# Attention projections: two items finished first, stores and fetches interleaved, the dense matmul burst moved ahead of the wait for q

## Chip, cores and metric

The kernel runs on one core of one Trainium2 chip. The metric is the device time of one execution in microseconds. Before the change the median of 3 runs is 794.84 us (794.73 to 795.61).

## What is computed

A sequence of four post-norm blocks on 2 x 1024 tokens of width 128: a state-space block, a mixture of 64 experts, an attention block, and a top-1 mixture of 8 experts, each followed by a layer norm. The change lies in the attention block, which holds two layers, one global and one local:

```python
def global_latent_attn(x, wq, w_kv_down, w_k_up, w_v_up, wo):
    q = split_heads(x @ wq, H)
    latent = x @ w_kv_down
    k = split_heads(latent @ w_k_up, KVH)
    v = split_heads(latent @ w_v_up, KVH)
    q, k = (rope(q, BASE_G), rope(k, BASE_G))
    q, k = (qk_norm(q), qk_norm(k))
    k, v = (repeat_kv(k), repeat_kv(v))
    return merge_heads(sdpa(q, k, v, causal)) @ wo

def local_gqa_attn(x, wq, wk, wv, wo):
    q = split_heads(x @ wq, H)
    k = split_heads(x @ wk, KVH)
    v = split_heads(x @ wv, KVH)
    q, k = (rope(q, BASE_L), rope(k, BASE_L))
    q, k = (qk_norm(q), qk_norm(k))
    mask = (diff >= 0) & (diff < WIN)
    return merge_heads(sdpa(q, k, v, mask)) @ wo

x = x + global_latent_attn(rmsnorm(x, norm1_w), ...)
x = x + local_gqa_attn(rmsnorm(x, norm2_w), ...)
```

There are 16 query heads of 8 channels on 4 key heads; the rotation is rope, and qk_norm divides by the root mean square of a head.

## The kernel before

The program is written by hand, engine by engine: each engine has a list of instructions in program order, and semaphores join them. No scheduler moves anything. For each attention layer (n = 0 global, n = 1 local) there is a stage of projections (pe_proj, act_proj, dve_proj, pool_parts, the first half of sp_attn) and then a core (pe_core, act_core, dve_core).

**The projections** work on five items of 128 x 512: item 0 is k of all tokens, items 1 to 4 are q of the four chunks of 512 tokens. Each item passes through these steps:

- TensorE projects it into a pair of PSUM banks (project, L1111 for k and L1114 for q). item_banks gives the pairs: item 0 banks 4 and 5, items 1 and 3 banks 2 and 3, items 2 and 4 banks 0 and 1. From item 3 on a project waits until the item two before has left its banks (rot_ready).
- VectorE rotates it (rotate: L1196, L1197 read the banks, L1198 adds in SBUF) and signals rot_ready.
- ScalarE squares it (squares, L1158), TensorE takes the mean over each head (mean_square, L1122), ScalarE makes a first guess of the reciprocal root and squares it (L1176, L1178; gs_ready).
- VectorE refines the guess and scales the item (finish: L308, L309, L1206), and signals item_normed (normed9 in the code).
- ScalarE copies the item in reduced precision, the high part (high_part, L1166), GpSimd subtracts it from the item, the low part (pool_parts, L1030; parts_ready).
- SyncE stores both parts to HBM (send, L1051) and fetches them back in the layout of the core: k by fetch_k (L1061, one for each of two batches), q by fetch_q (L1069, one for each chunk), four DMAs each. There are three buffers of parts.

Between mean squares TensorE also makes the values (values_in, L1133) in three portions. On VectorE the order is rotate 0, 1, then in turn a rotation two items ahead and a finish; on ScalarE squares, guesses and high parts alternate likewise:

```python
rotate(0)
rotate(1)
for i in range(NIT):
    if i + 2 < NIT:
        rotate(i + 2)
    finish(i)
```

On SyncE each send ends by waiting until its two stores have landed, and the fetch follows: k stored, k fetched for batch 0, then for each chunk stored and fetched, with k of batch 1 behind chunk 1.

**The core** goes through units of scores (L1281 and L1285), exp (L1337) and values (L1304). The first scores wait for k_in, q_in0 and for parts_ready of all five items, since the ring of exp results lies over the items. Before the first scores of the local core TensorE runs 16 dense bf16 matmuls into banks 0 to 3 (L1273), a burst whose results nothing reads; it stands behind the waits for k_in and q_in0 and ahead of the one for parts_ready.

Of the kernel before, what the change touches and what calls it, by code (L numbers as in the profile page):

```python
# [165 lines left out]
def build(nc, dram, out):  # L166
    f32, f32r, bf16 = mybir.dt.float32, mybir.dt.float32r, mybir.dt.bfloat16
    i32, u32 = mybir.dt.int32, mybir.dt.uint32
    ALU, ACT, AX = mybir.AluOpType, mybir.ActivationFunctionType, mybir.AxisListType
# [9 lines left out]
    with stack:  # L179
# [11 lines left out]
        eps = sb("eps", [128, 3])  # L191
# [840 lines left out]
        def sent(j):  # L1032

            return 32 * (j // 3 + 1)
# [4 lines left out]
        def sp_attn(sp, n):  # L1039
# [6 lines left out]
            def send(i):  # L1046
                j = NIT * n + i
                there = k_dram[n] if i == 0 else q_dram[n][:, :, tok(i - 1)]
                for a, ready in enumerate((high_ready, parts_ready)):
                    sp.wait_ge(ready, j + 1)  # L1050
                    sp.dma_start(there[a], part_halves[j % 3][a].bitcast(f32)).then_inc(parts_out[j % 3], 16)  # L1051
                sp.wait_ge(parts_out[j % 3], sent(j))

            def fetch_k(b):

                if n == 1 and b == 0:
                    sp.wait_ge(pads, PADS)
                for g in range(4):
                    there = k_dram[n][g // 2].rearrange("(b c r) t -> b r c t", b=B, c=2)[b]
                    here = k_raw[n][g::4, b, :] if n == 0 else k_raw[n][g::4, b, WIN:WIN + L]  # L1060
                    sp.dma_start(here.rearrange("r (c t) -> r c t", c=2), there).then_inc(k_in[b], 16)  # L1061

            def fetch_q(c):

                if n == 1 and c == 0:
                    sp.wait_ge(scores_ready, 2 * UG)
                for g in range(4):
# [1 line left out]
                    sp.dma_start(q_raw[g::4, c // 2, :, c % 2 * CH:c % 2 * CH + CH], there).then_inc(q_in[c], 16)  # L1069

            send(0)
            fetch_k(0)
            for i in range(1, NIT):
                send(i)
                fetch_q(i - 1)
                if i == 2:
                    fetch_k(1)
            for c in range(NCH):
                G = NCH * n + c
                s = G % 2  # L1080
# [66 lines left out]
        def act_proj(act, n):  # L1147
# [12 lines left out]
            def high_part(i):  # L1160
# [4 lines left out]
                    act.wait_ge(parts_out[j % 3], sent(j - 3))  # L1165
                act.activation(part_halves[j % 3][0], rot[i], ACT.Copy).then_inc(high_ready, 1)  # L1166

            squares(0)
            squares(1)
            for i in range(NIT + 1):  # L1170
                if i < NIT:
                    j = NIT * n + i
                    act.wait_ge(ms_ready, j + 1)
                    if i >= 2:
                        act.wait_ge(normed9, j - 1)
                    link(act, act.activation(rgs[i % 2], bank[6 + i % 2][:, :], ACT.Abs_reciprocal_sqrt,  # L1176
                                             bias=eps[:, 1:2]))
                    act.activation(rtm[i % 2], rgs[i % 2], ACT.Square).then_inc(gs_ready, 1)  # L1178
                if i >= 1:
                    high_part(i - 1)  # L1180
                if i + 2 < NIT:
                    squares(i + 2)

        def dve_proj(dve, n):
            if n == 1:
# [21 lines left out]

            rotate(0)
            rotate(1)
            for i in range(NIT):  # L1210
                if i + 2 < NIT:
                    rotate(i + 2)
                finish(i)
            dve.wait_ge(v_ready, 3 * (n + 1))
            dve.wait_ge(pads, PADS)
# [42 lines left out]
        def pe_core(pe, n):  # L1258
# [3 lines left out]
            def scores(u, hp):  # L1262
# [5 lines left out]
                        pe.wait_ge(k_in[b], 64 * (n + 1))  # L1268
                    pe.wait_ge(q_in[o // per_chunk[n]], 64 * (n + 1))
                if u == 0:  # L1270
                    if n == 1 and hp == 0:
                        for k in range(16):
                            pe.matmul(bank[k % 4][:, :], band_b[:, :], spread(ident_b[:, :], 1, 4), start=True, stop=True)  # L1273
                    pe.wait_ge(parts_ready, NIT * (n + 1))
                else:
                    pe.wait_ge(exp_done, 2 * (base_u[n] + u) + hp - 1)
# [31 lines left out]
            def outputs(c):  # L1308
# [3 lines left out]
                    pe.wait_ge(resid_ready, NCH * (2 + n) + c - 1)  # L1312
                pe.matmul(bank[6 + G % 2][:, :], wo[:, :], o_rows[G % 2], start=True, stop=True).then_inc(wo_ready, 1)

            scores(0, 0)
            scores(0, 1)
            for u in range(len(U) + D_OUT):
# [413 lines left out]
```

## Time and profile before

| | us |
|---|---|
| median of 3 runs | 794.84 |
| profiled execution, own time | 793.35 |
| its span, first to last instruction | 791.5 |
| TensorE busy in the span | 613.3 (77%) |
| VectorE busy | 508.0 (64%) |
| ScalarE busy | 414.3 (52%) |
| GpSimd busy | 135.2 (17%) |

The shares of busy time are means over stages with different limits. The two stages of projections lie at about 326 to 363 us and 542 to 579 us of the span. The chain of waits, followed back from the last instruction, says in each what released the next step; the timeline gives start and duration of each instruction.

### The profile page before, as it was taken

How to read it: one execution, taken by the hardware profiler on the slowest of the kernel's cores; microseconds unless marked ns; L12 is line 12 of the kernel's file. 1: busy time of each engine (PE TensorE's matmuls, PEld its weight loads, DVE VectorE, ACT ScalarE, POOL GpSimd, SP SyncE). 2: the span in 40 equal slices, each digit the busy share in tenths (PEclk: the TensorE clock that was granted, in tenths of full speed). 3: DMA queues.
4: the chain of work that ended last, by engine and by line, in shares of the span. 5: the costliest groups of instructions: out<-in, count | busy, mean ns of one | idle time of the engine just before them, and what ended most of it. 6: DMA issues, size and time to landing. Idle time of an engine off the chain costs nothing.

```text
span 791.5 us, 12075 instructions
## 1 busy us (share of the span) xinstructions
PE 613.3 (77%) x4620; PEld 346.5 (44%) x4620; DVE 508.0 (64%) x972; ACT 414.3 (52%) x576; POOL 135.2 (17%) x142
## 2 busy tenths in 40 slices
PE   3987997767999997785999899835599947049990
PEld 1446783546887784241222222211333315037770
DVE  8999999797887687685351752246914656105675
ACT  4721111454777777447999999832556616013340
POOL 0100000583100003021000000002300000642654
PEclk9998988769999999785999999958899967569995
DMA  5008003000000005026400000000463100262531
GB/s 187 0 6 162 3 5 120 0 1 0 1 2 0 1 2 241 20 80 206 140 1 1 28 27 1 1 27 0 158 188 97 38 27 0 67 201 80 163 111 33
DMA packets 32425, 48.01 MB, mean 61 GB/s; under 512 B 13479, under 2 KB 18537, under 8 KB 31561
## 3 DMA queue, kind: packets, MB, share of 16 engines
q1 hardware_dynamic: 28737, 36.35, 14.7%
q0 software_dynamic: 3632, 10.90, 4.1%
q8 instruction: 37, 0.61, 0.3%
q14 instruction: 19, 0.16, 0.1%
HBM read 34.70 MB, written 10.34 MB: 57 GB/s over the span
## 4 chain that ended last, share of the span: by engine, by line
PE 48%; DVE 29%; issue 7%; ACT 7%; DMA 3%; POOL 3%; SPq 2%; POOLq 0%; ACTq 0%; DVEq 0%
PE banks L1304 7%; PE banks L1285 6%; ACT work L1337 4%; PE banks L237 4%; PE banks L238 4%; PE banks L239 4%; PE banks L1467 4%; DVE work L309 3%; PE banks L1477 3%; PE banks L1281 2%; DVE work L308 2%; PE banks L814 2%; POOL x_sorted L1556 2%; SPq L1086 2%; PE banks L279 2%
## 5 line engine op out<-in xcount | busy, mean ns | idle before, releaser
L1337 ACT ACTIVATE work<-banks 128x1024 f32<-128x1024 f32 (+2 forms) x192 | 173.4, 953 | 36.0 <-PE banks L1285 34.7
L1285 PE MATMUL banks<-half 32*128 32x512 f32 (+2 forms) x384 | 89.2, 488 | 14.7 <-POOL half L1030 6.7
L1304 PE MATMUL banks<-work,arena 128*32 128x512 f32 (+2 forms) x768 | 97.2, 579 | 2.8 <-DVE work L1374 2.3
L1285 PEld LDWEIGHTS banks<-half 32*128 32x128 f32 x384 | 35.6, 186 | 111.0 <-ACT work L1337 83.6
L1374 DVE TENSOR_TENSOR work<-work,cst 128x1024 f32<-128x1024 f32 x32 | 38.2, 1222 | 65.7 <-ACT work L1337 65.7
L891 ACT ACTIVATE arena<-banks,w_m_b 128x512 f32<-128x512 f32 x80 | 55.2, 690 | 43.5 <-PE banks L239 43.4
L237 PE MATMUL banks<-half 128*128 128x512 f32 x160 | 67.1, 420 | 3.5 <-ACT half L895 2.0
L238 PE MATMUL banks<-half 128*128 128x512 f32 x160 | 64.5, 403 | 0.0
L239 PE MATMUL banks<-half 128*128 128x512 f32 x160 | 64.5, 403 | 0.0
L952 DVE TENSOR_TENSOR arena<-arena,banks 128x512 f32<-128x512 f32 x64 | 44.0, 687 | 24.7 <-ACT arena L891 23.7
L1347 DVE COPY arena<-banks 128x512 f32<-128x512 f32 (+2 forms) x40 | 23.3, 584 | 49.1 <-PE banks L1304 49.1
L875 DVE TENSOR_TENSOR half<-arena,half 128x512 fp32r<-128x512 f32 x74 | 52.5, 715 | 3.6 <-ACT half L901 2.2
L1615 DVE SCALAR_TENSOR_TENSOR arena<-banks,arena 128x128 f32<-128x128 f32 x30 | 9.1, 346 | 54.7 <-PE banks L1487 39.6
L1516 ACT ACTIVATE arena<-banks 128x256 f32<-128x256 f32 x15 | 5.8, 384 | 69.9 <-PE banks L1455 69.9
L901 ACT ACTIVATE half<-arena 128x512 fp32r<-128x512 f32 x64 | 39.8, 623 | 0.2 <-DVE arena L952 0.2
L405 PE MATMUL banks<-xn,arena 128*128 128x512 f32 x64 | 30.0, 632 | 12.7 <-DVE arena L605 12.7
L1356 DVE RECIPROCAL arena<-arena 128x128 f32<-128x128 f32 x32 | 30.2, 945 | 11.2 <-DMA arena<-arena 11.2
L237 PEld LDWEIGHTS banks<-half 128*128 128x128 f32 x160 | 31.5, 197 | 13.5 <-issue 3.5
L1467 PE MATMUL banks<-arena 128*128 128x256 f32 x120 | 31.1, 406 | 6.2 <-ACT arena L1516 6.2
L546 ACT ACTIVATE work<-banks 128x512 f32<-128x512 f32 x8 | 4.8, 597 | 58.6 <-PE banks L456 58.6
L1565 POOL DMA_INDIRECT out<-arena x30 | 29.2, 975 | 35.0 <-DVE arena L1647 28.3
L1019 POOL TENSOR_TENSOR X<-X,work 128x512 f32<-128x512 f32 x4 | 5.1, 1266 | 175.9 <-DVE xn L323 175.9
(270 smaller groups left out, 1188.9 us busy)
## 6 DMA issues: line engine op xcount, KB each, us to landing
half<-q_parts SPq DMA_DIRECT2D x32, 256.0 KB, 3.8
q_parts<-half SPq DMA_DIRECT2D x16, 256.0 KB, 4.2
arena<-arena SPq DMA_DIRECT2D x64, 64.0 KB, 2.1
arena<-in_rope SPq DMA_DIRECT2D x2, 1536.0 KB, 8.0
half<-k_parts SPq DMA_DIRECT2D x16, 128.0 KB, 2.9
x_sorted<-in_empty SPq DMA_DIRECT2D x1, 1950.0 KB, 13.9
arena<-x_sorted SPq DMA_DIRECT2D x15, 130.0 KB, 3.8
w_m_w<-in_m_w SPq DMA_DIRECT2D x1, 1280.0 KB
```

The source lines that it names most:

```text
L237: pe.matmul(o, wh, xh, start=start, stop=False)
L238: pe.matmul(o, wh, xl, start=False, stop=False)
L239: return pe.matmul(o, wl, xh, start=False, stop=stop)
L875: eng.tensor_tensor(low, (hidw if kb < KB1 else hid)[n % 3], high.bitcast(f32), SUB)\
L891: ins = act.activation(hid[n % 3], bank[n % 3][:, :], ACT.Silu, bias=b1)
L901: act.activation(h_halves[m % 3][0], hidw[m % 3], ACT.Copy).then_inc(high_done, 1)
L952: dve.tensor_tensor(hidw[n % 3], hid[n % 3], bank[3 + before[n] % 3][:, :], MUL).then_inc(scaled, 1)
L1285: ins = pe.matmul(bank[kv][:, 0:4 * w].rearrange("p (h q) -> p h q", h=4), k_rows[n][r, b, k0:k0 + 128], q_rows[r, b, :, q0:q0 + w], start ...
L1304: ins = pe.matmul(bank[4 + o % 2][32 * kv:32 * kv + 32, 0:4 * w], vt[n][:, tile, kv, :], p[:, kv % 2 * CH:kv % 2 * CH + 4 * w], start=(kt ...
L1337: act.activation(p, two[hp][:, :, 0:4 * w], ACT.Exp, scale=HD ** -0.5).then_inc(exp_done, 1)
L1374: dve.tensor_tensor(v, v, causal, MUL).then_inc(masked, 1)
L1467: ins = pe.matmul(bank[2 + 2 * (j % 2) + k // 2][:, SL * (k % 2):SL * (k % 2) + SL], w_slice[j % NW][:, 128 * k:128 * k + 128], xt[j % 2], ...
```

## The change

On VectorE items 0 and 1 are finished before rotation 2, and rotations 2, 3 and 4 then come in a row ahead of finishes 2, 3 and 4. On ScalarE the guesses and high parts of items 0 and 1 come ahead of the square of item 2, and the guess of an item is split from its high part. On SyncE a send no longer waits for its own stores: the waits go to the fetches (stored), and the parts of q's first chunk are stored ahead of the fetch of k. The later stores and fetches are interleaved by hand. The burst goes from inside the first scores to the start of the local core, where it waits for all five rotations only.

```diff
@@ -1049,10 +1049,14 @@
                 for a, ready in enumerate((high_ready, parts_ready)):
                     sp.wait_ge(ready, j + 1)
                     sp.dma_start(there[a], part_halves[j % 3][a].bitcast(f32)).then_inc(parts_out[j % 3], 16)
+
+            def stored(i):
+                j = NIT * n + i
                 sp.wait_ge(parts_out[j % 3], sent(j))
 
             def fetch_k(b):
-
+                if b == 0:
+                    stored(0)
                 if n == 1 and b == 0:
                     sp.wait_ge(pads, PADS)
                 for g in range(4):
@@ -1061,7 +1065,7 @@
                     sp.dma_start(here.rearrange("r (c t) -> r c t", c=2), there).then_inc(k_in[b], 16)
 
             def fetch_q(c):
-
+                stored(c + 1)
                 if n == 1 and c == 0:
                     sp.wait_ge(scores_ready, 2 * UG)
                 for g in range(4):
@@ -1069,12 +1073,16 @@
                     sp.dma_start(q_raw[g::4, c // 2, :, c % 2 * CH:c % 2 * CH + CH], there).then_inc(q_in[c], 16)
 
             send(0)
+            send(1)
             fetch_k(0)
-            for i in range(1, NIT):
-                send(i)
-                fetch_q(i - 1)
-                if i == 2:
-                    fetch_k(1)
+            fetch_q(0)
+            send(2)
+            send(3)
+            fetch_q(1)
+            send(4)
+            fetch_k(1)
+            fetch_q(2)
+            fetch_q(3)
             for c in range(NCH):
                 G = NCH * n + c
                 s = G % 2
@@ -1165,21 +1173,30 @@
                     act.wait_ge(parts_out[j % 3], sent(j - 3))
                 act.activation(part_halves[j % 3][0], rot[i], ACT.Copy).then_inc(high_ready, 1)
 
+            def guesses(i):
+                j = NIT * n + i
+                act.wait_ge(ms_ready, j + 1)
+                if i >= 2:
+                    act.wait_ge(normed9, j - 1)
+                link(act, act.activation(rgs[i % 2], bank[6 + i % 2][:, :], ACT.Abs_reciprocal_sqrt,
+                                         bias=eps[:, 1:2]))
+                act.activation(rtm[i % 2], rgs[i % 2], ACT.Square).then_inc(gs_ready, 1)
+
             squares(0)
             squares(1)
-            for i in range(NIT + 1):
-                if i < NIT:
-                    j = NIT * n + i
-                    act.wait_ge(ms_ready, j + 1)
-                    if i >= 2:
-                        act.wait_ge(normed9, j - 1)
-                    link(act, act.activation(rgs[i % 2], bank[6 + i % 2][:, :], ACT.Abs_reciprocal_sqrt,
-                                             bias=eps[:, 1:2]))
-                    act.activation(rtm[i % 2], rgs[i % 2], ACT.Square).then_inc(gs_ready, 1)
-                if i >= 1:
-                    high_part(i - 1)
-                if i + 2 < NIT:
-                    squares(i + 2)
+            guesses(0)
+            guesses(1)
+            high_part(0)
+            high_part(1)
+            squares(2)
+            guesses(2)
+            squares(3)
+            guesses(3)
+            squares(4)
+            high_part(2)
+            guesses(4)
+            high_part(3)
+            high_part(4)
 
         def dve_proj(dve, n):
             if n == 1:
@@ -1207,9 +1224,12 @@
 
             rotate(0)
             rotate(1)
-            for i in range(NIT):
-                if i + 2 < NIT:
-                    rotate(i + 2)
+            finish(0)
+            finish(1)
+            rotate(2)
+            rotate(3)
+            rotate(4)
+            for i in range(2, NIT):
                 finish(i)
             dve.wait_ge(v_ready, 3 * (n + 1))
             dve.wait_ge(pads, PADS)
@@ -1268,9 +1288,6 @@
                         pe.wait_ge(k_in[b], 64 * (n + 1))
                     pe.wait_ge(q_in[o // per_chunk[n]], 64 * (n + 1))
                 if u == 0:
-                    if n == 1 and hp == 0:
-                        for k in range(16):
-                            pe.matmul(bank[k % 4][:, :], band_b[:, :], spread(ident_b[:, :], 1, 4), start=True, stop=True)
                     pe.wait_ge(parts_ready, NIT * (n + 1))
                 else:
                     pe.wait_ge(exp_done, 2 * (base_u[n] + u) + hp - 1)
@@ -1312,6 +1329,10 @@
                     pe.wait_ge(resid_ready, NCH * (2 + n) + c - 1)
                 pe.matmul(bank[6 + G % 2][:, :], wo[:, :], o_rows[G % 2], start=True, stop=True).then_inc(wo_ready, 1)
 
+            if n == 1:
+                pe.wait_ge(rot_ready, NIT * (n + 1))
+                for k in range(16):
+                    pe.matmul(bank[k % 4][:, :], band_b[:, :], spread(ident_b[:, :], 1, 4), start=True, stop=True)
             scores(0, 0)
             scores(0, 1)
             for u in range(len(U) + D_OUT):
```

VectorE in the local layer's projections, before: from the last operation of rotation 1 to the first of rotation 3. banks0 to banks3 are pairs of PSUM banks (banks0 the pair of items 2 and 4, banks1 of items 1 and 3, banks3 that of the mean squares), work is SBUF.

```order
L1198 TENSOR_TENSOR work<-work 128x512 [waits vector_step]
L1196 TENSOR_TENSOR work<-banks0,arena 128x512 [waits parts_ready,pr_ready]
L1197 TENSOR_TENSOR work<-banks0,arena 128x512 [waits vector_step]
L1198 TENSOR_TENSOR work<-work 128x512 [waits vector_step]
L308 SCALAR_TENSOR_TENSOR work<-banks3,work 128x512 [waits gs_ready]
L309 SCALAR_TENSOR_TENSOR work<-work 128x512 [waits vector_step]
L1206 SCALAR_TENSOR_TENSOR work<-work 128x512 [waits vector_step]
L1196 TENSOR_TENSOR work<-banks1,arena 128x512 [waits parts_ready,pr_ready]
```

And now, from the same operation of rotation 1 to rotation 2:

```order
L1215 TENSOR_TENSOR work<-work 128x512 [waits vector_step]
L308 SCALAR_TENSOR_TENSOR work<-banks3,work 128x512 [waits gs_ready]
L309 SCALAR_TENSOR_TENSOR work<-work 128x512 [waits vector_step]
L1223 SCALAR_TENSOR_TENSOR work<-work 128x512 [waits vector_step]
L308 SCALAR_TENSOR_TENSOR work<-banks3,work 128x512 [waits gs_ready]
L309 SCALAR_TENSOR_TENSOR work<-work 128x512 [waits vector_step]
L1223 SCALAR_TENSOR_TENSOR work<-work 128x512 [waits vector_step]
L1213 TENSOR_TENSOR work<-banks0,arena 128x512 [waits parts_ready,pr_ready]
L1214 TENSOR_TENSOR work<-banks0,arena 128x512 [waits vector_step]
L1215 TENSOR_TENSOR work<-work 128x512 [waits vector_step]
```

Finish 0 and finish 1 (the rows that wait for gs_ready) now stand ahead of rotation 2 (the rows that read banks0); before, rotation 2 stood ahead of finish 0 and finish 1 behind rotation 3.

TensorE, from the values ahead of the last mean square of the local layer to its first scores, before:

```order
L1133 MATMUL banks<-w_l_kv,xn 128x32 x6
L1122 MATMUL banks<-work,cst 128x512 [waits item_normed,rsq_ready]
L1273 MATMUL banks<-ident_b,band_b 128x512 [waits q_in0,k_in0]
L1273 MATMUL banks<-ident_b,band_b 128x512 x15
L1281 MATMUL banks<-ident_b,band_b 128x344 [waits parts_ready]
L1281 MATMUL banks<-ident_b,band_b 128x344
L1285 MATMUL banks<-half 128x344 x2
```

And now:

```order
L1141 MATMUL banks<-w_l_kv,xn 128x32 x6
L1130 MATMUL banks<-work,cst 128x512 [waits item_normed,rsq_ready]
L1335 MATMUL banks<-ident_b,band_b 128x512 [waits rot_ready]
L1335 MATMUL banks<-ident_b,band_b 128x512 x15
L1298 MATMUL banks<-ident_b,band_b 128x344 [waits parts_ready,q_in0,k_in0]
L1298 MATMUL banks<-ident_b,band_b 128x344
L1302 MATMUL banks<-half 128x344 x2
```

The burst kept its place in the row, and its waits went: it now waits for the rotations, and the first scores for k_in0 and q_in0.

SyncE in the local layer, from the store of k to the store of the second chunk of q, before:

```order
L1051 DMA k_parts<-half 128x512 [waits high_ready]
L1051 DMA k_parts<-half 128x512 [waits parts_ready]
L1061 DMA half<-k_parts 32x2x512 [waits pads,parts_out2]
L1061 DMA half<-k_parts 32x2x512 x3
L1051 DMA q_parts<-half 128x512 [waits high_ready]
L1051 DMA q_parts<-half 128x512 [waits parts_ready]
L1069 DMA half<-q_parts 32x4x512 [waits scores_ready,parts_out0]
L1069 DMA half<-q_parts 32x4x512 x3
L1051 DMA q_parts<-half 128x512 [waits high_ready]
```

And now:

```order
L1051 DMA k_parts<-half 128x512 [waits high_ready]
L1051 DMA k_parts<-half 128x512 [waits parts_ready]
L1051 DMA q_parts<-half 128x512 [waits high_ready]
L1051 DMA q_parts<-half 128x512 [waits parts_ready]
L1065 DMA half<-k_parts 32x2x512 [waits pads,parts_out2]
L1065 DMA half<-k_parts 32x2x512 x3
L1073 DMA half<-q_parts 32x4x512 [waits scores_ready,parts_out0]
L1073 DMA half<-q_parts 32x4x512 x3
L1051 DMA q_parts<-half 128x512 [waits high_ready]
```

The two stores of q's first chunk moved ahead of the fetch of k, and with them the wait for the low part of item 1.

## Rows read from the trace of the kernel before

**Rows 1.** Chain of waits, global layer: start us, us, what.

```profile
361.43 1.27 POOL half L1030
...
362.83 0.85 PE banks L1285 x4
```

**Rows 2.** Chain of waits, local layer.

```profile
563.58 3.12 DMA q_parts<-half
...
568.64 4.87 DMA half<-q_parts
573.65 5.28 PE banks L1273 x16
578.93 0.29 PE banks L1281 x2
...
582.90 0.72 PE banks L1304 x8
...
585.12 0.72 PE banks L1304 x8
```

**Rows 3.** Timeline, global projections: start us, us, engine, line, what, count, idle before.

```profile
334.24 3.36 PE L1114 MATMUL banks<-xn,w_g_q 128*128 128x512 f32 x4
...
340.57 0.69 DVE L1196 TENSOR_TENSOR work<-banks,arena 128x512 f32<-128x512 f32 x1 [0.80 <-PE banks L1114]
...
341.04 0.63 ACT L1178 ACTIVATE work<-work 128x512 f32<-128x512 f32 x1
...
342.63 0.68 DVE L308 SCALAR_TENSOR_TENSOR work<-banks,work 128x512 f32<-128x512 f32 x1
...
344.91 1.10 PE L1122 MATMUL banks<-work,cst 128*128 128x512 f32 x2
...
346.12 1.20 DVE L1198 TENSOR_TENSOR work<-work 128x512 f32<-128x512 f32 x1
...
349.29 0.68 DVE L1196 TENSOR_TENSOR work<-banks,arena 128x512 f32<-128x512 f32 x1
...
354.12 2.04 PE L1122 MATMUL banks<-work,cst 128*128 128x512 f32 x2 [2.50 <-DVE work L1206]
...
354.72 1.71 POOL L1030 TENSOR_TENSOR half<-work,half 128x512 fp32r<-128x512 f32 x1 [3.34 <-ACT half L1166]
...
358.31 1.65 DVE L309 SCALAR_TENSOR_TENSOR work<-work 128x512 f32<-128x512 f32 x1
```

**Rows 4.** Timeline, local projections.

```profile
551.75 0.63 ACT L1178 ACTIVATE work<-work 128x512 f32<-128x512 f32 x1
...
556.36 1.10 PE L1122 MATMUL banks<-work,cst 128*128 128x512 f32 x2
...
557.29 1.88 PE L1114 MATMUL banks<-xn,w_l_q 128*128 128x512 f32 x4
...
560.73 0.68 DVE L1196 TENSOR_TENSOR work<-banks,arena 128x512 f32<-128x512 f32 x1
...
572.16 1.27 POOL L1030 TENSOR_TENSOR half<-work,half 128x512 fp32r<-128x512 f32 x1 [1.29 <-ACT half L1166]
...
574.79 3.02 SPq L1069 DMA_DIRECT2D half<-q_parts  x4
```

**Rows 5.** Stretches: us, busy of PE, PEld, DVE, ACT, POOL, PEclk, DMA, GB/s.

```profile
352.00:356.00 4.00, 1.88 (x2) 0.50 (x2) 3.86 (x6) 2.43 (x4) 1.28 (x1) 0.50 0.50 181
563.00:566.00 3.00, 0.74 (x4) 0.50 (x4) 2.93 (x5) 2.37 (x4) 0.00 (x0) 1.00 0.83 270
569.00:572.00 3.00, 0.00 (x0) 0.00 (x0) 2.93 (x4) 0.64 (x2) 1.70 (x1) 0.50 0.84 272
575.00:578.00 3.00, 3.00 (x11) 1.13 (x10) 0.00 (x0) 0.00 (x0) 0.00 (x0) 0.66 0.61 128
```

**Rows 6.** Chain of waits, whole span: value matmuls of the global core.

```profile
370.04 1.86 PE banks L1304 x8
...
375.05 1.00 PE banks L1304 x8
```

## Prediction

> **What bounds it now.** I read the chain of waits first, for the two stretches that the change touches: the projections and the start of the core, of the global layer and of the local one. In the global stage the chain ends with GpSimd's low part of item 4 (361.43 us), and the first scores follow at 362.83 [rows 1]. So the wait that ends last there is parts_ready, all five items. In the local stage the chain runs over the store of q's first chunk (563.58), its fetch (568.64 plus 4.87), the sixteen dense matmuls (573.65, 5.28 us), and only then the scores at 578.93 [rows 2]. But the low part of item 4 ends there at 572.16 + 1.27 = 573.43 [rows 4]: fetch and parts arrive together, and the burst stands behind both.
>
> Next I read the timeline, because rotations and finishes are one serial list on VectorE. Three operations of some 0.69 us, a rotation or a finish, take 2.06 us until the next one may start (340.57 to 342.63 [rows 3]). An operation on SBUF alone that meets GpSimd's low part stretches: a rotation's add to 1.20 (346.12), a finish's operation to 1.65 (358.31), and the low part from 1.27 to 1.71 (354.72) [rows 1, 3]. And the projection of item 4 writes the two banks of item 2, so it waits for rotation 2, besides standing behind mean square 2 on TensorE.
>
> **Global stage, step by step.** Guess 0 ends at 341.04 + 0.63, so finish 0 can start at 341.70, where it now waits behind rotation 2 until 342.63 [rows 3]. That 0.9 us is all that is won. Finish 1 starts 2.05 later, at 343.75. Finish 0 is through at 343.85; ScalarE's high part (0.63 like the operation at 341.04, with 0.08 to hand over, an estimate) releases GpSimd at 344.58, inside finish 1: the low part takes 1.71, and the last operation of finish 1, started at 345.2, ends after 1.65, at 346.84. Rotation 2 thus starts at 346.76 instead of 340.57, 6.2 us late. Its add meets the low part of item 1 (1.20) and ends at 349.4. ScalarE's square takes 0.68, so mean square 2 starts at 350.1 instead of 344.91 [rows 3]: 5.2 late.
>
> TensorE then has had no work since 344.91 at the latest, when the value matmuls ahead of mean square 2 were done. How its clock stands after such a pause of 5 us the trace does not show at this place. The ends are a mean square of 1.10 us (344.91) or 2.04 (354.12), and a projection of 1.88 or 3.36 [rows 3, 4]. I take the long ones, by the nearest row: at 354.12 TensorE had idled 2.50 us, and the granted clock of that stretch is 0.50 [rows 3, 5]. Then item 4 is projected from 352.1 to 355.4, and rotation 4 starts at 355.6 instead of 349.29 [rows 3]: 6.3 late. VectorE, done with rotation 3 at 351.4, idles for 4 us ahead of it. With the short ones all of it is 2.5 us less.
>
> Behind rotation 4 something comes back, since guess 2 is long done: rotation 4 (2.06), finish 2 (2.05), finishes 3 and 4 (about 3.05 each, both met by a low part), high part 0.71, low part 1.27 and 0.13 to TensorE. That is 12.3 us, to 367.9, where 349.29 to 362.83 is 13.5 now [rows 1, 3]. Net **+5.1 us**, bounds +2.5 and +7.5 (the upper if the half clock also doubles the value matmuls and mean squares 3 and 4, which finish 4 waits for).
>
> **Local stage.** The same sum with its own rows. Guess 0 ends at 551.75 + 0.63, finish 0 starts at 552.41, finish 1 at 554.46, its last operation ends at 557.55 behind the low part of item 0, rotation 2 ends at 560.1, and mean square 2 starts at 560.8 instead of 556.36: 4.4 late, all of it a pause of TensorE [rows 4]. With the long mean square and projection, project 4 ends near 566.1 and rotation 4 starts at 566.3 instead of 560.73 [rows 4], 5.6 late; 12.3 us later, at **578.6**, parts_ready is full. It is now at 573.43 + 0.13. With the short ones it is 576.2.
>
> The burst waits for rotation 4 alone, but stands behind mean square 4. That follows rotation 4 (done at 568.4), guess 3 and a square on ScalarE, and ends near 571. The burst runs from there to 575 or 576, beside the tail of finishes. So 5.28 us leave the path [rows 2], and 5.0 come back: the scores start at 578.6 instead of 578.8, **−0.2 us**, bounds −2.5 and +0.6.
>
> The SP queue does what the change says. The low part of item 1 is out at 559.6, its store lands by 563 (3.12), the fetch of q is issued behind the fetch of k until 565.5 and lands by 570.5 (4.87 for the last) [rows 2]: 8 us before it is wanted. I cost the edits on SP at nothing. Their cover is the late parts_ready; were it gone, q's fetch would bind at 570.5. The fetch of chunk 1, issued at 574.79 now [rows 4], would come some 2 us later; the local core takes 2.2 us a unit (582.90 to 585.12 [rows 2]) and comes to chunk 1 after six units, past 591, so nothing waits. On ScalarE the high parts of items 3 and 4 also wait for the stores of items 0 and 1, long landed.
>
> **The clock at the start of the local core.** Now the burst touches the scores. After the change TensorE pauses for 2.5 to 4 us between them. The clock was still 1.00 in 563 to 566, with TensorE nearly idle, and 0.50 in 569 to 572 [rows 5]; it was 0.50 at 354.12 after 2.50. I take a cold start. Price: the burst got the clock back 3.4 us after it began (0.66 on the mean of 575 to 578 is 1.0 us at full clock, from 577.0 [rows 2, 5]); the value matmuls take 1.86 us at half and 1.00 at full clock [rows 6], so 3.4 us of cold work do 1.8 us of warm work: **+1.6**. Bounds: 0, and 4.2 if it lasts as in the global core, which started at 362.83 and was still at 1.86 at 370.04 [rows 1, 6].
>
> The Trainium skill (TensorE: Matmul & The Clock Gate, section HAM oscillation — how this bites in real kernels) has the rule that speaks against this move: dense work followed by a wait falls back to the half clock, and the next work starts cold. By that rule the burst is spent for nothing, as in my sum; if the clock outlived the pause, the sum would be 1.6 lower.
>
> **Sum.** +5.1 − 0.2 + 1.6 = +6.5. On the profiled execution (793.35 us, span 791.5) that is 799.9; the median of the runs shown, 794.84, is 1.5 higher, and I predict against it: **801.3 us**. A measurement of this kernel can tell about 0.2%, 1.6 us, from no change.
>
> **Rivals.**
> 1. *Faster: the reordering costs nothing.* VectorE has the same thirty operations. If rotation 4 of the local layer started by 560.73 as now, parts_ready would be full at 573.6 and the scores would start there, 5.2 us sooner, with nothing lost in the global stage: 789.6. It turns at 578.8, the start of the scores now. For it: TensorE is idle for much of the last 10 us of the stage [rows 5], and fetch and burst really leave the path. Against it: item 4 has the banks of item 2, so rotation 2 behind two finishes pushes project 4. Chance 0.07.
> 2. *The clock stays full.* With mean squares of 1.10 and projections of 1.88 in both stages, and a warm core, it is +2.5 and −2.5: 794.8, no change. For it: 1.00 in 563 to 566. Against it: 0.50 at 354.12 [rows 5]. Chance 0.13.
> 3. *A long cold start.* The local core's small matmuls bring the clock back as late as the global core's: +4.2 instead of +1.6, with the local parts at their upper bound (+0.6): 5.1 + 0.6 + 4.2, so 804.7. Chance 0.18.
>
> That the change does not do what it says is excluded for the order, which stands as written; that q's first chunk comes sooner is part of the forecast and buys nothing.
>
> **Numbers.** The forecast has 0.62. The range leaves out rival 1 and most of rival 2: 796.6 to 804.7. Faster by over 0.2%: rival 1 and a little of rival 2, 0.09. Within 0.2%: the rest of rival 2 and the low end of the forecast, 0.12. Slower: 0.79.
>
> **What would show it.** Right: in the global stage rotation 2 starts near 346.8, VectorE idles some 4 us ahead of rotation 4 until TensorE's projection, and the first scores come at 367 to 369. In the local stage the burst ends ahead of the last low part, parts_ready and no fetch ends the wait for the first scores, and from the stage's start to them it is about as long as before. The granted clock is 0.50 in the first 3 us of the local core. Wrong: rotation 4 no later than now, the first local scores released by a fetch, or a shift of the global core under 2 us.

## The result, and the profile after

| | us |
|---|---|
| after, median of 4 runs | 841.51 (840.41 to 845.49) |
| before, median of 4 runs | 795.23 (794.73 to 798.63) |
| ratio, with its 95% interval | 1.058 [1.0552, 1.0607] |
| profiled execution after, and its span | 840.41, 838.5 |

The change makes the kernel 5.8% slower. The sign and the order of the steps were as predicted; the size was not: 801.3 us was predicted, 804.7 at most. In three kernels of the experiments the executions fall into two groups, some 25 to 46 us apart and told apart by the mean granted clock; their ratio is that of the faster group, and how many fell into the other stands beside it.

I read the chain of waits first, as before (start us, us, what). Line numbers have moved: of after, the scores are L1298 and L1302, the values L1321, the burst L1335. Cold and warm stand for a granted clock of 0.50, the lower of the two levels (1.2 GHz), and of 1.00, the upper (2.4 GHz).

```profile
367.29 1.27 POOL half L1030
...
368.70 0.85 PE banks L1302 x4
...
548.29 3.64 PE banks L1119 x16
...
582.79 1.28 POOL half L1030
584.08 0.14 issue
584.21 0.73 PE banks L1298 x2
...
590.60 1.31 PE banks L1321 x8
...
594.43 1.31 PE banks L1321 x8
```

The first global scores start at 368.70 instead of 362.83 [rows 1]: +5.87. In the local stage fetch and burst are gone from the chain, the last low part stands there in their place, and the first scores start 35.92 us after the stage does (584.21 − 548.29). Before, the stage started at 542.41 in the chain of waits, and the scores stood at 578.76 in the timeline: 36.35.

```profile
542.41 2.74 PE banks L1111 x9
...
578.76 0.46 PE L1281 MATMUL banks<-ident_b,band_b 86*128 86x344 bf16 x2
```

So the local stage gives back 0.43. But then a unit of the local core takes 3.83 us (590.60 to 594.43), where it took 2.22 [rows 2].

Next the timeline of after, both stages (columns as in [rows 3]).

```profile
346.66 0.68 DVE L1213 TENSOR_TENSOR work<-banks,arena 128x512 f32<-128x512 f32 x1
...
350.01 2.08 PE L1130 MATMUL banks<-work,cst 128*128 128x512 f32 x2 [5.30 <-ACT work L1166]
351.87 3.62 PE L1122 MATMUL banks<-xn,w_g_q 128*128 128x512 f32 x4
...
355.53 0.69 DVE L1213 TENSOR_TENSOR work<-banks,arena 128x512 f32<-128x512 f32 x1 [4.19 <-PE banks L1122]
...
363.45 0.69 DVE L308 SCALAR_TENSOR_TENSOR work<-banks,work 128x512 f32<-128x512 f32 x1 [0.73 <-ACT work L1183]
...
567.11 2.08 PE L1130 MATMUL banks<-work,cst 128*128 128x512 f32 x2 [4.75 <-ACT work L1166]
...
571.64 0.69 DVE L1213 TENSOR_TENSOR work<-banks,arena 128x512 f32<-128x512 f32 x1 [3.19 <-PE banks L1122]
...
577.39 3.62 PE L1335 MATMUL banks<-ident_b,band_b 128*128 128x512 bf16 x16
...
584.21 0.73 PE L1298 MATMUL banks<-ident_b,band_b 86*128 86x344 bf16 x2 [3.21 <-POOL half L1030]
...
590.53 1.38 PE L1321 MATMUL banks<-work,arena 128*32 128x344 f32 x8
...
677.05 2.47 PE L1321 MATMUL banks<-work,arena 128*32 128x336 f32 x16
```

Rotation 2 starts at 346.66 (340.57 before), mean square 2 after a pause of TensorE of 5.30 us, project 4 is through at 355.49, and VectorE idles 4.19 us ahead of rotation 4: the global rows stand in the order of the prediction. In the local stage the burst runs from 577.39 to 581.01, off the path. The scores wait for GpSimd alone, after TensorE has idled 3.21 us.

The stretches show what the scores then meet. Columns as in [rows 5]; after, from the burst to the end of the local core:

```profile
577.40:581.00 3.60, 3.60 (x17) 1.46 (x15) 3.53 (x4) 1.95 (x3) 2.31 (x2) 1.00 0.53 200
581.00:584.20 3.20, 0.01 (x1) 0.02 (x1) 2.50 (x3) 1.91 (x2) 1.78 (x2) 0.99 0.46 124
584.20:678.50 94.30, 94.29 (x384) 26.16 (x388) 24.23 (x45) 35.48 (x48) 0.00 (x0) 0.50 0.19 61
```

And the kernel before, the local core, with the last values from its timeline:

```profile
578.70:632.60 53.90, 53.73 (x374) 18.52 (x371) 23.14 (x43) 34.78 (x47) 0.00 (x0) 1.00 0.34 109
```

```profile
632.60 1.67 PE L1304 MATMUL banks<-work,arena 128*32 128x336 f32 x16
```

The clock is still full in the pause (0.99), falls to half as the scores begin, and stays there for all of the core. TensorE is counted busy 94.29 of 94.30 us, and still the clock does not rise. Before, the same 24 units (two exps a unit) took 53.90 at 1.00, up to the last values.

The sum closes: +5.87 at the global scores, −0.43 in the local stage, 95.31 − 55.51 = +39.80 in the local core (584.21 to 679.52 after, 578.76 to 634.27 before, from its first scores to the end of its last values), and +1.75 in what follows (838.5 − 679.52 = 158.98 against 791.5 − 634.27 = 157.23). That is 47.0, the difference of the spans.

### The profile page after: what moved, and what is told of

Read it like the earlier page. It is cut to its first block, busy times and chain, and to the rows that moved or that the text cites. A ratio compares the mean times of both kernels' runs of the same rounds, so it can differ in the third digit from the quotient of the medians.

```text
span 838.5 us, 12075 instructions
## 1 busy us (share of the span) xinstructions
PE 658.0 (78%) x4620; PEld 355.5 (42%) x4620; DVE 509.1 (61%) x972; ACT 414.4 (49%) x576; POOL 133.9 (16%) x142
## 3 DMA queue, kind: packets, MB, share of 16 engines
q1 hardware_dynamic: 28737, 36.35, 13.7%
## 4 chain that ended last, share of the span: by engine, by line
PE 51%; DVE 28%; issue 7%; ACT 7%; POOL 3%; DMA 2%; SPq 1%; POOLq 0%; ACTq 0%; DVEq 0%
PE banks L1321 8%; PE banks L1302 7%; PE banks L237 4%; PE banks L238 4%; PE banks L239 4%; PE banks L1298 4%; ACT work L1358 4%; PE banks L1488 4%; DVE work L309 3%; PE banks L1498 2%; DVE work L308 2%; PE banks L814 2%; POOL x_sorted L1577 2%; SPq L1094 1%; PE banks L279 1%
## 5 line engine op out<-in xcount | busy, mean ns | idle before, releaser
L1321 PE MATMUL banks<-work,arena 128*32 128x512 f32 (+2 forms) x768 | 111.3, 659 | 2.5 <-DVE work L1395 2.2
L1302 PE MATMUL banks<-half 32*128 32x512 f32 (+2 forms) x384 | 100.4, 547 | 14.3 <-POOL half L1030 6.7
L1302 PEld LDWEIGHTS banks<-half 32*128 32x128 f32 x384 | 40.5, 211 | 123.8 <-ACT work L1358 83.3
L1298 PE MATMUL banks<-ident_b,band_b 86*128 86x344 bf16 (+1 forms) x96 | 36.0, 479 | 3.2 <-POOL half L1030 3.2
L1566 POOL DMA_INDIRECT arena<-in_experts,arena x15 | 14.7, 981 | 148.8 <-DVE arena L1618 134.5
L1488 PE MATMUL banks<-arena 128*128 128x256 f32 x120 | 32.2, 417 | 6.1 <-ACT arena L1537 6.1
L1377 DVE RECIPROCAL arena<-arena 128x128 f32<-128x128 f32 x32 | 30.2, 944 | 10.1 <-DMA arena<-arena 10.1
```

Source lines behind the costliest of these rows:

```text
L1298: pe.matmul(bank[kv][:, 0:4 * w].rearrange("p (h q) -> p h q", h=4), band_b[0:w, :], spread(ident_b[0:w, 0:w], 1, 4), start=True, stop=False)
L1302: ins = pe.matmul(bank[kv][:, 0:4 * w].rearrange("p (h q) -> p h q", h=4), k_rows[n][r, b, k0:k0 + 128], q_rows[r, b, :, q0:q0 + w], start ...
L1321: ins = pe.matmul(bank[4 + o % 2][32 * kv:32 * kv + 32, 0:4 * w], vt[n][:, tile, kv, :], p[:, kv % 2 * CH:kv % 2 * CH + 4 * w], start=(kt ...
L1488: ins = pe.matmul(bank[2 + 2 * (j % 2) + k // 2][:, SL * (k % 2):SL * (k % 2) + SL], w_slice[j % NW][:, 128 * k:128 * k + 128], xt[j % 2], ...
```

## Experiments

The theory after the result: the pause between burst and scores lets the clock fall, and the matmuls of the local core cannot raise it again. The rivals: something else slows the local core (the bunched stores and fetches, or the parts that come in another order); or the core does raise the clock, only later; or the burst was never what raised it.

**The burst put back behind the waits**, all else as in after.

```diff
                     pe.wait_ge(parts_ready, NIT * (n + 1))
+                    if n == 1 and hp == 0:
+                        for k in range(16):
+                            pe.matmul(bank[k % 4][:, :], band_b[:, :], spread(ident_b[:, :], 1, 4), start=True, stop=True)
...
-            if n == 1:
-                pe.wait_ge(rot_ready, NIT * (n + 1))
-                for k in range(16):
-                    pe.matmul(bank[k % 4][:, :], band_b[:, :], spread(ident_b[:, :], 1, 4), start=True, stop=True)
             scores(0, 0)
```

> The changed kernel with the burst put back behind the waits for k, q and all parts, directly ahead of the local scores. Theory (the long local core is the half clock alone, because the core's own matmuls hold a clock but cannot raise it, and the burst came too early): the global stage stays 5.9 us late, the local scores start 4.5 to 6 us later than in the kernel before counted from the stage's start, the core runs at 2.2 us a unit and the granted clock is 1.00 in it: about 806 us. Rival (the new order of stores and fetches, or the bunched parts, slow the core): the core stays at 3.8 us a unit and the time above 830 us.

Measured: 808.07 us (before 798.19 on the same chip), ratio 1.0124 [1.01, 1.0147]. Its stretches, from the pause to the core:

```profile
580.00:584.00 4.00, 0.00 (x0) 0.00 (x0) 3.51 (x4) 1.85 (x2) 2.71 (x2) 0.58 0.54 157
584.20:589.30 5.10, 5.05 (x17) 1.99 (x18) 0.00 (x0) 0.00 (x0) 0.00 (x0) 0.68 0.94 321
589.30:640.00 50.70, 50.53 (x353) 17.43 (x351) 20.97 (x38) 33.01 (x45) 0.00 (x0) 1.00 0.25 81
```

The burst starts cold after a pause, pays 5.18 us on the path, and the core behind it runs at 1.00. So the position of the burst carries the loss; the rest of the change, with the burst on the path, costs 9.9 us (808.07 − 798.19). My terms without the clock, +5.1 and −0.2, and the burst's 5.18 make 10.1. That the bunched stores or the order of the parts slow the core falls.

**Parts of the change alone**, three kernels beside it, each made from the kernel before: the burst moved; the stores and fetches moved; both. The moved burst:

```diff
-                    if n == 1 and hp == 0:
-                        for k in range(16):
-                            pe.matmul(bank[k % 4][:, :], band_b[:, :], spread(ident_b[:, :], 1, 4), start=True, stop=True)
...
+            if n == 1:
+                pe.wait_ge(rot_ready, NIT * (n + 1))
+                for k in range(16):
+                    pe.matmul(bank[k % 4][:, :], band_b[:, :], spread(ident_b[:, :], 1, 4), start=True, stop=True)
             scores(0, 0)
```

> The kernel before with the move of the burst alone; VectorE, ScalarE and SyncE keep their order. The burst starts behind the last mean square, near 567, and ends near 572; q lands at 573.6, so the pause is under 2 us. Theory (it is the length of the pause that decides): the clock outlives it, the scores start 5.1 us sooner, 790 us. Rival (any burst ahead of a wait is lost): the core runs at the half clock, 790 + 41 = 831 us.

Measured: 816.85 us, ratio 1.0254 [1.0208, 1.03]. This is between the two numbers that I had set against each other. The stretches:

```profile
568.40:573.80 5.40, 5.36 (x17) 1.90 (x15) 5.30 (x6) 2.33 (x4) 3.15 (x2) 0.68 0.50 151
573.80:575.80 2.00, 0.00 (x0) 0.00 (x0) 1.03 (x2) 1.53 (x2) 1.27 (x1) 1.00 0.90 323
575.80:578.50 2.70, 2.56 (x14) 1.02 (x14) 0.00 (x0) 1.62 (x3) 0.00 (x0) 1.00 0.14 47
580.00:632.00 52.00, 52.00 (x220) 13.90 (x220) 11.77 (x22) 19.96 (x27) 0.00 (x0) 0.50 0.31 107
638.00:650.00 12.00, 12.00 (x83) 4.14 (x82) 6.93 (x13) 8.09 (x11) 0.00 (x0) 1.00 0.11 40
```

The pause is 2.0 us, the scores start at full clock and run at it for at least 2.7 us, and only then it falls. It rises again near 637, behind the two output matmuls of a finished chunk:

```profile
632.65 2.07 PE L1310 MATMUL banks<-arena,w_l_o 128*128 128x512 f32 x2
...
635.79 1.38 PE L1301 MATMUL banks<-work,arena 128*32 128x344 f32 x8
637.10 0.46 PE L1278 MATMUL banks<-ident_b,band_b 84*128 84x336 bf16 x2
```

So the move of the burst alone loses the clock. And my theory fell in the form that the pause alone decides: here the clock outlives the pause and falls among the first scores. (The rows of the timeline show the rise by durations: the values at 635.79 still take 1.38, the scores at 637.10 take 0.46, where the cold ones of after take 0.73 to 0.75.)

The stores and fetches alone:

```diff
...
             send(0)
+            send(1)
             fetch_k(0)
-            for i in range(1, NIT):
-                send(i)
-                fetch_q(i - 1)
-                if i == 2:
-                    fetch_k(1)
+            fetch_q(0)
+            send(2)
+            send(3)
...
```

> The kernel before with the new order on SyncE alone; the burst is in its old place. The store of q's first chunk no longer runs beside the fetch of k and the fetch of q starts some 0.6 us sooner, so the burst and the scores do: 794.6 us, at least 793.5. Rival (the order on SyncE delays k or a later chunk): over 796 us.

Measured: 795.91 us, ratio 0.9985 [0.9966, 1.0003]: no change that can be told. In the profiled execution the burst starts at 572.86 instead of 573.65; but its local stage started sooner too (541.80, before 542.41), so the earlier fetch is worth 0.18 us of that. The burst takes 6.42 us instead of 5.28, cold for most of it, and uses up more than this gain. Both moves together:

> The kernel before with the burst moved and the new order on SyncE, VectorE and ScalarE as before. q lands up to 1 us sooner, the parts bind at 573.5. Theory: like the move alone, 790 us if the clock outlives the pause, 831 us if not; the order on SyncE is worth under 1 us.

Measured: 826.79 us, ratio 1.0357 [1.0335, 1.038]. The pause is 1.77 us, released by GpSimd; the clock falls near 578.7 and rises near 660, behind the second pair of output matmuls (656.43), the first (631.6) having passed without a rise. So when the clock comes back inside the core is not fixed: in these two kernels it follows a pair of output matmuls, the first or the second, and in after the pairs inside the core (from 642.8 on) brought no rise.

**A burst that reaches the scores.** After, with 32 dense matmuls instead of 16.

```diff
-                for k in range(16):
+                for k in range(32):
```

> The changed kernel with the burst in its new place, but 32 matmuls long instead of 16, so that it lasts from 577.4 until the parts are ready near 584.2. Theory (the pause behind the burst lets the clock fall, and the local core cannot raise it): no pause, granted clock 1.00 through the local core, units of 2.2 us; what is left over the kernel before is the late parts alone, +5.4 us, about 1.007 times before. Rival (the new place itself is at fault, or the reordered stores): still over 1.03.

Measured, 10 executions: eight at 798.19 to 804.20, two at 838.37 and 843.98. Ratio of the eight: 1.0039 [1.0019, 1.0059] (before 798.69). In the profiled one of the eight the first scores follow 0.2 us behind the last low part (587.08, and 585.60 + 1.27 = 586.87), so the bridge is nearly free, and the clock is 1.00 through the core. With the clock kept, the rest of the change costs 1.5 to 4.7 us. The mean granted clock of the two others is 0.835 and 0.824, of the eight 0.871 to 0.884: a burst that reaches the scores does not keep the clock each time.

The same on the kernel before, with the store order and the burst of the change but not its order on VectorE and ScalarE, and 26 dense matmuls:

```diff
...
+            if n == 1:
+                pe.wait_ge(rot_ready, NIT * (n + 1))
+                for k in range(26):
+                    pe.matmul(bank[k % 4][:, :], band_b[:, :], spread(ident_b[:, :], 1, 4), start=True, stop=True)
```

> The version that should beat both: the old order on VectorE and ScalarE, the new order on SyncE, and the burst ahead of the waits with 26 matmuls, so that it runs from 568 to 575, when the parts are ready. Theory: scores start some 4.5 to 5 us sooner than before and the core is at the full clock: 0.994 times before. Rival (a short pause is left, the clock falls on some executions): above 1.02.

Measured, 7 executions: five at 789.87 to 795.55, ratio 0.992 [0.99, 0.9941], and two at 820.36 and 833.15. The profiled one is of the latter: the scores follow the burst without a pause, and the clock falls near 581, with TensorE 1.91 of 2 us busy in each of the stretches 578 to 580 and 580 to 582.

**A burst in the middle of the core.** After, with 16 more dense matmuls at the seventh unit of the local core.

```diff
             for u in range(len(U) + D_OUT):
+                if n == 1 and u == 6:
+                    for k in range(16):
+                        pe.matmul(bank[6][:, :], band_b[:, :], spread(ident_b[:, :], 1, 4), start=True, stop=True)
```

> The changed kernel with 16 more dense matmuls into a free bank behind unit 6 of the local core. Theory (only the start is missing; once raised, the core's own matmuls hold the clock): units of 3.8 us up to the extra burst and of 2.2 us behind it, 17 units times 1.6 less 5 us for the burst, so some 22 us less than the changed kernel: about 1.03 times before. Rival (something else holds the clock down in this core): the clock stays 0.50 or falls back, and the time grows by the extra burst to over 1.06.

Measured: 819.27 us, ratio 1.024 [1.0218, 1.0261], 22 us less than after (841.51) in spite of 5.06 us of added work. Its burst starts at 611.40; the stretches on both sides of it:

```profile
586.00:612.00 26.00, 24.74 (x98) 7.10 (x99) 3.12 (x7) 11.17 (x15) 1.11 (x1) 0.52 0.54 164
616.00:640.00 24.00, 24.00 (x169) 8.30 (x166) 11.17 (x20) 14.60 (x20) 0.00 (x0) 1.00 0.13 45
```

The same scores and values run at 0.50 ahead of it and at 1.00 behind it, to the end of the core. Scores and values together hold a full clock and did not raise it; the dense matmuls raised it. This is the step that the prediction lacked.

**No burst.** The kernel before without its 16 dense matmuls, whose results nothing reads.

```diff
-                    if n == 1 and hp == 0:
-                        for k in range(16):
-                            pe.matmul(bank[k % 4][:, :], band_b[:, :], spread(ident_b[:, :], 1, 4), start=True, stop=True)
```

> The kernel before without any burst (the burst's results are read by nothing, so nothing is left out of the computation). Theory: the burst's 5.2 us leave the path and the local core runs at the half clock until an output matmul happens to raise it: 1.02 to 1.045 times before. Rival (the core's own small matmuls raise the clock within about 9 us, as in the global core; this was the upper bound of the prediction): 0.995 to 1.0 times before.

Measured: 830.86 us, ratio 1.0398 [1.0377, 1.0418]. The start of its core:

```profile
572.00:578.50 6.50, 0.00 (x0) 0.02 (x1) 5.15 (x6) 3.07 (x4) 3.20 (x3) 0.50 0.73 233
578.50:640.00 61.50, 61.49 (x246) 17.17 (x246) 12.49 (x23) 23.67 (x32) 0.00 (x0) 0.50 0.29 95
```

No pause behind a burst is needed for the loss: a core that starts cold stays so for 87 us. Only near 666 does the clock rise (0.91 on the mean of 666 to 668), behind the second pair of output matmuls (661.85) and 5 us before the last values end. The rival that the local core raises its clock by itself, as the global core does in some 12 us [rows 1, 6], falls. The burst is worth some 32 us (830.86 − 798.69) in the kernel before, six times the 5.28 us that it occupies there.

One price for a cold microsecond fits all of these losses. In after 39.80 of 95.31 cold us are lost, 0.42 a us. The cold stretches of some 58, 82 and 88 us (burst alone, both moves, no burst) then cost 24, 34 and 37 us, and counted from the stage's start the scores stand 4.9, 5.2 and 4.6 us sooner than before: 19, 29 and 32 us, where 18.7, 28.6 and 32.2 were measured.

**Does more dense work ahead of the scores keep the clock, or dense work among them?** Two kernels side by side, both from the kernel with 26 dense matmuls above. One has 36:

```diff
-                for k in range(26):
+                for k in range(36):
```

> The same bridging version with 36 matmuls ahead of the waits and nothing among the units. The burst ends 2 us after the parts are ready, so the scores start 2 us later than with 26: 0.994 to 0.995 times before where the clock holds. Theory: dense work up to the scores does not protect the thin first units, and some executions still run at the half clock (815 us or more). Rival (only a pause lets the clock fall): none does.

Measured, 6 executions: two at 790.00 and 790.66, ratio 0.9918 [0.9886, 0.995]; four at 827.88 to 834.73. The profiled one is of the four. TensorE's timeline at the start of the core:

```profile
568.47 9.22 PE L1323 MATMUL banks<-ident_b,band_b 128*128 128x512 bf16 x36
577.52 0.46 PE L1286 MATMUL banks<-ident_b,band_b 86*128 86x344 bf16 x2
577.91 0.43 PE L1290 MATMUL banks<-half 32*128 32x344 f32 x2
...
581.78 1.38 PE L1309 MATMUL banks<-work,arena 128*32 128x344 f32 x8
```

And the stretches of the same run:

```profile
571.50:577.50 6.00, 6.00 (x29) 2.72 (x28) 3.20 (x4) 1.91 (x2) 1.76 (x2) 1.00 0.78 281
577.50:580.00 2.50, 2.42 (x14) 0.95 (x13) 0.00 (x0) 1.49 (x2) 0.00 (x0) 1.00 0.83 234
580.00:582.00 2.00, 1.92 (x12) 0.80 (x16) 0.00 (x0) 1.60 (x3) 0.00 (x0) 0.82 0.89 286
586.00:640.00 54.00, 54.00 (x224) 14.63 (x216) 13.35 (x24) 19.89 (x28) 0.00 (x0) 0.50 0.17 56
```

Six us of dense work at full clock right up to the scores, no pause, and the clock falls all the same, among the first scores: the first value matmuls start at 581.78 and take 1.38, as in after. It comes back near 663 (0.70 on the mean of 662 to 664), and 82 cold us at 0.42 are 34 us, most of what the executions that lost the clock are longer by (37 to 45). The other kernel puts four dense matmuls behind each of the first three units of scores:

```diff
+            def dense(m):
+                for k in range(m):
+                    pe.matmul(bank[6][:, :], band_b[:, :], spread(ident_b[:, :], 1, 4), start=True, stop=True)
             scores(0, 0)
             scores(0, 1)
+            if n == 1:
+                dense(4)
...
                 if u + 1 < len(U):
                     scores(u + 1, 1)
+                if n == 1 and u < 2:
+                    dense(4)
```

> The bridging version (old order on VectorE and ScalarE, new order on SyncE, 26 matmuls ahead of the waits) with three times 4 dense matmuls among the first units, behind the second half of the scores of units 0, 1 and 2, into a free bank. Theory (the clock falls some 3 us after the burst because the first units, scores without values, are too thin to hold it; with dense work until the values come it holds): no execution above 1.02, and 12 x 0.216 = 2.6 us of matmuls of which some 1.5 lie in TensorE's waits for exp: 0.993 to 0.995 times before. Rival (the fall is a matter of the burst's length or of chance): one execution in four still at 815 us or more.

Measured: 795.29 us, ratio 0.997 [0.9945, 0.9995] (before 795.97); all six executions between 790.27 and 796.09. Stretches:

```profile
574.00:578.00 4.00, 4.00 (x22) 1.60 (x21) 0.00 (x0) 2.34 (x4) 0.00 (x0) 1.00 0.56 150
578.00:630.00 52.00, 52.00 (x364) 18.08 (x362) 23.10 (x43) 32.40 (x44) 0.00 (x0) 1.00 0.33 107
```

None of six lost the clock, against two of seven with the same 26 dense matmuls and nothing among the scores, and four of six with 36. At two in seven, six in a row without a loss would still come about one time in eight, so that this place protects the clock is not shown. What speaks for it: in every profile with a fall at the start of the local core, the fall lies ahead of the first values, where TensorE has scores alone (581.1 and 582.56 with 26, 581.3 and 581.78 with 36, 579.1 and 580.42 with the burst alone); once values ran among the scores, no profile shows a fall until the core ended.

The gain is smaller than I expected, 0.3% where the five with 26 that kept the clock have 0.8%, some 4 us. From the first scores to the third values it takes 10.78 us (573.91 to 584.69), where the kernel before takes 8.50 (578.76 to 587.26), so 2.3 of the three groups' 3.1 us lie on the path; the rest is within the two intervals. It is the one kernel here that is faster than the kernel before, by 0.05 to 0.55%, and has no execution that lost the clock; six do not exclude that some would.

## Why the prediction was wrong

By its own steps:

- *Global stage, +5.1 with bounds 2.5 and 7.5*: right, +5.87. Rotation 2 was put at 346.76 and came at 346.66; mean square 2 at 350.1, came at 350.01 with the long duration (2.08); rotation 4 at 355.6, came at 355.53. The 0.8 that is missing lies behind rotation 4: mean square 4 took 2.08 us again, so that guess 4 came late and VectorE waited 0.73 us ahead of finish 4 (363.45), which I had left out.
- *Local stage, −0.2*: right, −0.43. With the stage starting 5.88 later, rotation 4 was due at 572.2 and came at 571.64, the first scores were due at 584.5 and came at 584.21. Burst and fetch left the path, as the step said.
- *The edits on SP at nothing*: right as far as tried. The stores and fetches alone make 0.9985 [0.9966, 1.0003]; the fetch of q was issued at 568.99 in after, 15 us ahead of its use. With the burst moved, the kernel that has them too is 9.9 us slower (826.79 and 816.85), which the later return of the clock accounts for; why it came back later is open.
- *A cold start of the local core*: it came, the clock is 0.50 from the first scores on, and with the pause filled eight of ten executions kept the clock. **This term was mis-sized, and it is the step that failed**: I put +1.6 on it, with 0 and 4.2 as its bounds, and it measured +39.80, most of the difference of 47.0. What was wrong in it was the premise that the local core regains the clock within a few us: in after it never did inside the core, and without any burst only after 87 us. I took the price from how long the burst needed to get the clock back (3.4 us) and the upper bound from the global core. Both prices come from other matmuls than the local core's. That those do not raise the clock the profile of before could not show, as it never had them cold; but the one rise that it showed there lay inside the burst [rows 5]. The right upper bound was that the clock is not regained in the core at all: 24 units at twice 2.22 us [rows 2], some 53 us more, and a rival with a chance of its own.
- *The rivals*: the long cold start was the nearest, and its 804.7 fell short by the same mistake, as it let the local core regain the clock like the global one. That the clock stays full was wrong for both stages (mean square 2 took 2.08 us in each) and for the core. That the reordering costs nothing was wrong: rotation 4 of the local stage stood 18.32 us after the stage's start (560.73 [rows 4] less 542.41) and came 23.35 after it (571.64 − 548.29), and the global stage lost 5.87.

The rule that I cited from the Trainium skill (TensorE: Matmul & The Clock Gate, section HAM oscillation — how this bites in real kernels), that dense work followed by a wait starts the next work cold, agrees with after (0.99 in the pause, 0.50 from 584.2). In the two kernels with a pause of about 2 us the next work did not start cold: it ran at 1.00 for at least 2.7 us before the fall. I let the rule price only the start. Here the traces go further: the fall needs no wait (the 36 dense matmuls), and one fall can last for the stage.

Left open: the kernel before has, by their times, kept the clock in all 45 of its executions measured here (794.73 to 800.43), with 16 dense matmuls that start at half clock and see it rise inside the burst (0.66 on the mean of 575 to 578 [rows 5]), and the scores right behind. The 26 or 36 dense matmuls ahead of the same scores lose it in 2 of 7 and 4 of 6, the 32 in after in 2 of 10. One difference shows in the profiles: where no execution lost it (before, burst put back, stores alone, and behind the burst midway) the clock rises inside the burst, in its last 2 us; with 26, 36 and 32 dense matmuls it had been full for 3.7, 6.4 and 14 us when the scores began. Whether this decides was not tried, and which property of the small matmuls (rows, columns, type) keeps them from raising the clock was not separated.

## What to carry to other kernels

Dense matmuls that nobody reads can be what sets the clock of the stage behind them; before such a burst is moved off the path, bound its worth by the whole stage at half clock, not by the first few microseconds. Where the stage's own matmuls are small, look for a place in a trace where they ran cold, and see if the clock ever came back there; without one, the case that it does not belongs among the rivals. If the burst has to move, dense work among the first small matmuls is worth a trial, though not proven here, and the run is to be repeated more than a few times, since the loss may show in some executions only.

## What the runs showed of the hardware

- TensorE can be counted busy 94.29 of 94.30 us at the half clock, 0.50, without regaining the full one (local core of after), and the same matmuls keep 1.00 for the rest of the core once 16 dense matmuls stand between them (0.52 ahead of the burst midway, 1.00 behind it). The Trainium skill (TensorE: Matmul & The Clock Gate, section Why this matters for your kernels) advises to keep TensorE continuously busy to get to the full clock; in these rows being busy was not enough, and the measurement decides.
- The clock fell with hardly any idle time ahead of it: 1.00 in 577.5 to 580, 0.82 in 580 to 582, 0.50 behind that, TensorE busy 2.42 of 2.50 and 1.92 of 2.00 (36 dense matmuls).
- Whether the clock outlives the first scores can differ from one execution of a kernel to the next: with 36 dense matmuls, on one chip, the mean granted clock was 0.877 and 0.881 at 790.66 and 790.00 us, and 0.829 to 0.833 at 827.88 to 834.73.
- A cold microsecond of the local core cost 0.42 us (39.80 of 95.31 in after), and the same price gives the losses of three other kernels within 1 us.
